# Early reads of adapter numbers, and a last tile finished by halves of sequences

**Profiler page.** How to read it: one execution, slowest core, us unless ns; L and a number is a source line. 1 busy time by engine, 2 the same in 40 slices (tenths; PEclk the granted TensorE clock), 3 DMA queues, 4 the chain that set the end, 5 groups by cost and what they waited for, 6 DMA issues and landing times.

```text
span 446.1 us, 7538 instructions
## 1 busy us (share of the span) xinstructions
PE 434.4 (97%) x2615; PEld 365.7 (82%) x2615; DVE 299.6 (67%) x545; ACT 191.4 (43%) x364; POOL 144.3 (32%) x193
## 2 busy tenths in 40 slices
PE   8998999999999999999997999999999999999995
PEld 8998989888888888787886888888888888888874
DVE  7933765678778876676642676695576669985645
ACT  4823222566666654543421354444454444333200
POOL 0113322289476450120020575553224002233100
PEclk9999999999999999999999999999999999999999
DMA  7998996355536544996577576561115068999622
GB/s 250 424 375 277 356 349 220 147 211 192 213 132 246 190 165 155 342 374 204 188 214 272 188 249 219 152 208 49 47 48 183 12 207 261 358 322 379 237 95 95
DMA packets 37463, 98.16 MB, mean 220 GB/s; under 512 B 4500, under 2 KB 10420, under 8 KB 36020
## 3 DMA queue, kind: packets, MB, share of 16 engines
q1 hardware_dynamic: 31444, 78.71, 50.4%
q0 software_dynamic: 5440, 18.94, 12.5%
q10 hardware_dynamic: 544, 0.07, 0.1%
HBM read 79.93 MB, written 17.78 MB: 219 GB/s over the span
## 4 chain that ended last, share of the span: by engine, by line
PE 85%; DMA 8%; issue 2%; DVE 2%; ACT 1%; POOLq 1%; SPq 1%; POOL 0%; ACTq 0%
PE bk L1516 15%; PE bk L1518 15%; PE bk L1517 15%; PE bk L1776 7%; PE bk L1697 4%; PE bk L1699 4%; PE bk L1698 4%; PE bk L1744 4%; PE bk L1609 4%; PE bk L1611 3%; PE bk L1610 3%; PE bk L1438 3%; DMA toep<-k_dram 3%; DMA k_dram<-k_sb 2%; DMA we_sb<-we 1%
## 5 line engine op out<-in xcount | busy, mean ns | idle before, releaser
L1516 PE MATMUL bk<-y_hi,w_hi 128*128 128x512 f32 x308 | 120.8, 392 | 0.4 <-ACT both_sb L1208 0.3
L1517 PE MATMUL bk<-y_lo,w_hi 128*128 128x512 f32 x308 | 119.9, 389 | 0.0
L1518 PE MATMUL bk<-y_hi,w_lo 128*128 128x512 f32 x308 | 119.9, 389 | 0.0
L1516 PEld LDWEIGHTS bk<-y_hi,w_hi 128*128 128x128 f32 x308 | 57.8, 188 | 14.0 <-issue 2.1
L1518 PEld LDWEIGHTS bk<-y_hi,w_lo 128*128 128x128 f32 x308 | 57.8, 188 | 12.0
L1517 PEld LDWEIGHTS bk<-y_lo,w_hi 128*128 128x128 f32 x308 | 57.8, 188 | 11.8
L753 DVE TENSOR_TENSOR w_lo<-stage,w_hi 128x512 fp32r<-128x512 f32 (+1 forms) x44 | 29.4, 668 | 41.9 <-ACT w_hi L1148 41.8
L1349 POOL TENSOR_TENSOR sums<-stage 128x256 f32<-128x256 f32 x22 | 18.2, 825 | 77.8 <-DMA stage<-wgu 66.2
L1379 POOL DMA_DIRECT2D mb<-aw_dram x40 | 21.6, 541 | 66.7 <-issue 35.0
L1776 PE MATMUL bk<-uy,toep 128*128 x256 | 39.1, 314 | 2.1 <-DMA toep<-k_dram 2.0
L1776 PEld LDWEIGHTS bk<-uy,toep 128*128 128x128 f32 x256 | 37.1, 191 | 4.2 <-issue 2.5
(11 more groups left out here) (143 smaller groups left out, 726.7 us busy)
## 6 DMA issues: line engine op xcount, KB each, us to landing
stage<-wgu SPq DMA_DIRECT2D x22, 512.0 KB, 3.3
ds<-ds_dram SPq DMA_DIRECT2D x22, 512.0 KB, 4.8
mb<-aw_dram POOLq DMA_DIRECT2D x40, 272.0 KB, 4.0
toep<-k_dram SPq DMA_DIRECT2D x16, 512.0 KB, 5.7
mby<-aw_dram POOLq DMA_DIRECT2D x24, 272.0 KB, 5.6
ds_dram<-wd_pair SPq DMA_DIRECT2D x11, 512.0 KB, 2.8
dw<-ws_dram SPq DMA_DIRECT2D x21, 256.0 KB, 6.8
we_sb<-we SPq DMA_DIRECT2D x5, 1024.0 KB, 9.8
```

The lines of the kernel that those rows point to most:

```text
L1516: pe.matmul(bank[:, :], w_hi[:, f % 2, w, rows], y_hi[:, y, c, :], start=(start and c == 0), stop=False, skip_group_check=True)
L1517: pe.matmul(bank[:, :], w_hi[:, f % 2, w, rows], y_lo[:, y, c, :], start=False, stop=False, skip_group_check=True)
L1518: last = pe.matmul(bank[:, :], w_lo[:, f % 2, w, rows], y_hi[:, y, c, :], start=False, stop=(c == 1), skip_group_check=True)
```

**Timings so far.**

| | before |
|---|---|
| median of 3 runs | 449.14 us (448.29 to 449.48) |
| profiled execution, its own time | 447.73 us |
| span of the profiled execution | 446.1 us |
| PE busy | 434.4 us, 97% |
| DVE busy | 299.6 us, 67% |
| ACT busy | 191.4 us, 43% |
| POOL busy | 144.3 us, 32% |
| chain that ended last | PE 85%, DMA 8%, issue 2%, DVE 2% |
| granted TensorE clock, mean | 0.999 |

**Reference program.**

```python
x = x + ffn(s4d(x, lens))                        # silu(y Wg^T) * (y Wu^T), then Wd^T
w = weight[ids]                                  # ids: one adapter of 8 for each sequence
u = einsum('bsi,boi->bso', x, w)
logits = einsum('bsd,ed->bse', u, route_w)       # top 1 of 8 experts
h  = einsum('bsd,erd->bser', u, A)
wh = one_hot(top1) * top1_value * h
x  = x + einsum('bser,eor->bso', wh, Bw)
```

**Change tried.** GpSimd reads the numbers of tile 0's groups 2 and 3 into registers before it waits for `z_done`. The last three down steps of tile 3 run for each half of the sequences apart, so that a half's z, routing and transposition can start while the other half's down products run. The last tile has buffers of its own for the split routed values. The five products that nothing reads go away. The first of the four results is copied out of PSUM by ScalarE and added by GpSimd; the other three stay with VectorE. Each store writes one contiguous block of DRAM instead of rows of 256 values; the host's rearrangement follows.

```diff
-WARM_PRODUCTS = 5
+        last_hi = sb("last_hi", [P, TILE], F32R, r_uy + 24576)
+        last_lo = sb("last_lo", [P, TILE], F32R, r_uy + 26624)
...
+        END_STEPS = (22, 23, 24)
+        def half_tokens(rows, a):
+            return rows.rearrange("p (h b) -> p h b", b=BT)[:, :, a * BT // 2:(a + 1) * BT // 2]
...
-                sp.wait_ge(end_out, i + 1)
-                sp.dma_start(out[last + 2 * k:last + 2 * k + 2, :, a * HALF:(a + 1) * HALF].rearrange("c p d -> p c d"),
-                             out_half[:, i, :, :]).then_inc(last_out, 16)
+                if i == 0:
+                    sp.wait_ge(end_out_a, 1)
+                else:
+                    sp.wait_ge(end_out, i)
+                sp.dma_start(out[last + i], out_half[:, i, :, :].rearrange("p c t -> p (c t)")).then_inc(last_out, 16)
...
-            dve_end_x1(dve, *END_X1[0])
+            dve_end_x1(dve, 0, 0)
             dve_wht(dve, 2)
-            for c in range(C):
-                dve_out(dve, 2, c)
-            for c, seq in END_X1[1:]:
-                dve_end_x1(dve, c, seq)
+            dve_end_x1(dve, 0, 1)
+            dve_out(dve, 2, 0)
+            dve_out(dve, 2, 1)
+            dve_end_route(dve, 0)
+            dve_end_x1(dve, 1, 0)
+            dve_end_lo(dve, 0)
+            dve_end_x1(dve, 1, 1)
+            dve_out(dve, 2, 2)
+            dve_end_route(dve, 1)
+            dve_out(dve, 2, 3)
+            dve_end_lo(dve, 1)
+            dve_end_result(dve, 0, 1)
+            dve_end_result(dve, 1, 0)
+            dve_end_result(dve, 1, 1)
...
             for a in range(2):
                 tok = slice(a * HALF, (a + 1) * HALF)
-                act.wait_ge(end_wht_ps, a + 1)
-                act.wait_ge(o_done, (NT - 1) * C)
-                act.activation(wht_hi[:, tok], [s_ps, z_ps][a][:, 0:HALF], ACT.Copy).then_inc(end_wht, 1)
+                if a == 0:
+                    act.wait_ge(end_wht_ps, 1)
+                else:
+                    act.wait_ge(end_o, 1)
+                    act.activation(out_half[:, 0, :, :].rearrange("p c t -> p (c t)"), end_bank(0, 0)[:, :], ACT.Copy).then_inc(end_copied, 1)
+                    act.wait_ge(end_wht_ps, 2)
+                act.activation(last_hi[:, tok], [s_ps, z_ps][a][:, 0:HALF], ACT.Copy).then_inc(end_wht, 1)
...
+            def adapters(t, g):
+                first = t * BT + g * GB
+                return [pool.value_load(id_row[0:1, b:b + 1], min_val=0, max_val=E - 1) for b in range(first, first + GB)]
+            def gather(t, g, ids=None):
                 slot, arrived, _ = group_mb(t, g)
-                for j in range(GB):
-                    b = t * BT + g * GB + j
-                    e = pool.value_load(id_row[0:1, b:b + 1], min_val=0, max_val=E - 1)
+                for j, e in enumerate(ids or adapters(t, g)):
                     pool.dma_start(slot[:, j, :, :], aw_dram[:, bass.ds(e * (C * Z), C * Z)].rearrange("p (c z) -> p c z", c=C)).then_inc(arrived, 16)
...
             gather(0, 1)
+            ahead = [adapters(0, g) for g in (2, 3)]
             pool.wait_ge(z_done, 1)
-            gather(0, 2)
+            gather(0, 2, ahead[0])
             pool.wait_ge(z_done, 2)
-            gather(0, 3)
+            gather(0, 3, ahead[1])
...
+            pool.wait_ge(end_copied, 1)
+            pool.wait_ge(end_x1, 2)
+            pool.tensor_tensor(rows, rows, x, ALU.add).then_inc(end_out_a, 1)
...
+        def pe_end_down(pe, a, c, steps):
+            if a:
+                pe.wait_ge(end_x1, c + 1)
+            for step in steps:
...
+                for i in range(len(DOWN_PAIRS[g])):
...
+                    hi, lo = (half_tokens(v[j % 3][:, i, :], a) for v in (dh_hi, dh_lo))
+                    pe.matmul(out_ps, w[:, 0, d], hi, start=False, stop=False, skip_group_check=True)
+                    pe.matmul(out_ps, w[:, 0, d], lo, start=False, stop=False, skip_group_check=True)
+                    last = pe.matmul(out_ps, w[:, 1, d], hi, start=False, stop=True, skip_group_check=True)
...
-            for step in (22, 23, 24):
-                pe_down_step(pe, step, (0,))
+            pe_end_down(pe, 0, 0, END_STEPS)
             pe_wht(pe, 2, 1)
-            pe_down_step(pe, 22, (1,))
+            pe_end_down(pe, 0, 1, END_STEPS)
             pe_out(pe, 2, 0)
             pe_out(pe, 2, 1)
-            pe_down_step(pe, 23, (1,))
+            pe_end_z23(pe, 0)
+            pe_end_z(pe, 0, 0)
+            pe_end_z(pe, 0, 1)
+            pe_end_down(pe, 1, 0, END_STEPS)
+            pe_end_z23(pe, 1)
+            pe_end_wht(pe, 0)
+            pe_end_down(pe, 1, 1, END_STEPS[:1])
+            pe_end_z(pe, 1, 0)
+            pe_end_down(pe, 1, 1, END_STEPS[1:])
             pe_out(pe, 2, 2)
+            pe_end_z(pe, 1, 1)
             pe_out(pe, 2, 3)
-            pe_end(pe, "z23", 0, 0)
-            pe_end(pe, "z23", 1, 0)
-            pe_down_step(pe, 24, (1,))
+            pe_end_out(pe, 0, 0)
+            pe_end_wht(pe, 1)
+            pe_end_out(pe, 0, 1)
+            pe_end_out(pe, 1, 0)
+            pe_end_out(pe, 1, 1)
```

More of the change, by code:

```diff
@@ L268, in build @@
         o_done, out_ready, route = sem("o_done"), sem("out_ready"), sem("route")
+        end_down, end_copied, end_out_a = sem("end_down"), sem("end_copied"), sem("end_out_a")
         end_x1, end_zs, end_wh, end_wht_ps = sem("end_x1"), sem("end_zs"), sem("end_wh"), sem("end_wht_ps")
@@ L359, in ds_at @@
             return j % 4, 16 * (d * (6 if j % 4 < 2 else 5) + j // 4 + 1)
-        END_X1 = [(0, slice(0, BT)), (1, slice(0, BT // 2)), (1, slice(BT // 2, BT))]
+        END_STEPS = (22, 23, 24)
         END_CHUNKS = (2, 3, 0, 1)
[L364 to L367, removed]
+        def half_tokens(rows, a):
+            return rows.rearrange("p (h b) -> p h b", b=BT)[:, :, a * BT // 2:(a + 1) * BT // 2]
         def end_bank(a, k):
@@ L565, in _ @@
             for i in range(4):
-                a, k = divmod(i, 2)
-                sp.wait_ge(end_out, i + 1)
-                sp.dma_start(out[last + 2 * k:last + 2 * k + 2, :, a * HALF:(a + 1) * HALF].rearrange("c p d -> p c d"),
-                             out_half[:, i, :, :]).then_inc(last_out, 16)
+                if i == 0:
[3 more added lines that the diff above has]
+                sp.dma_start(out[last + i], out_half[:, i, :, :].rearrange("p c t -> p (c t)")).then_inc(last_out, 16)
             sp.wait_ge(out_done, 16 * 3 * C)
@@ L617, in dve_x1, with dve_end_x1 @@
             dve.tensor_tensor(x, [down_even, down_odd][t % 2][c][:, :], x, ALU.add).then_inc(x1_done, 1)
-        def dve_end_x1(dve, c, seq):
-            dve.wait_ge(down_done, 2 * len(DOWN) - 3 * (1 - c))
+        def dve_end_x1(dve, a, c):
+            dve.wait_ge(end_down, 2 * a + c + 1)
             dve.wait_ge(down_added, 4)
-            x, down = (v.rearrange("p (h b) -> p h b", b=BT)[:, :, seq] for v in (x1[1][:, c, :], down_ps["odd"][c][:, :]))
+            x, down = half_tokens(x1[1][:, c, :], a), half_tokens(down_ps["odd"][c][:, :], a)
             dve.tensor_tensor(x, down, x, ALU.add).then_inc(end_x1, 1)
@@ new lines, in dve_down_pairs, with dve_end_route @@
+            dve_end_x1(dve, 0, 1)
[12 more added lines that the diff above has]
+            dve_end_result(dve, 1, 1)
+        def dve_end_route(dve, a):
+            dve.wait_ge(end_zs, a + 1)
+            dve_pick(dve, (NT - 1) * 2 + a, end_z[a])
+            dve.wait_ge(wht_ps, (NT - 1) * 2)
+            if a:
+                dve.wait_ge(end_wht_ps, 1)
+            dve_weigh(dve, end_z[a]).then_inc(end_wh, 1)
@@ new lines, in dve_end_lo, with dve_end_result @@
+        def dve_end_lo(dve, a):
+            tok = slice(a * HALF, (a + 1) * HALF)
+            dve.wait_ge(end_wht, a + 1)
+            dve.tensor_tensor(last_lo[:, tok], [s_ps, z_ps][a][:, 0:HALF], last_hi[:, tok].bitcast(F32), ALU.subtract).then_inc(end_whtlo, 1)
+        def dve_end_result(dve, a, k):
+            dve.wait_ge(end_o, 2 * a + k + 1)
+            rows, sums_ = (v.rearrange("p (c h b) -> p c h b", c=2, h=H) for v in
+                           (out_half[:, 2 * a + k, :, :].rearrange("p c t -> p (c t)"), end_bank(a, k)[:, :]))
+            x = x1[1][:, 2 * k:2 * k + 2, :].rearrange("p c (h b) -> p c h b", b=BT)[:, :, :, a * BT // 2:(a + 1) * BT // 2]
+            dve.tensor_tensor(rows, sums_, x, ALU.add).then_inc(end_out, 1)
@@ L1120, in _ @@
             dve_down_pairs(dve)
-            for step, a, k in END_DVE:
-                dve_end(dve, step, a, k)
         def act_wht(act, t):
@@ L1372, in sums_of_wd @@
                 pool.tensor_tensor(s4, a12, s2, ALU.subtract).then_inc(ws_sums, 1)
-            def gather(t, g):
+            def adapters(t, g):
+                first = t * BT + g * GB
+                return [pool.value_load(id_row[0:1, b:b + 1], min_val=0, max_val=E - 1) for b in range(first, first + GB)]
+            def gather(t, g, ids=None):
                 slot, arrived, _ = group_mb(t, g)
-                for j in range(GB):
```

(64 more changed lines are left out.)

**Effect.** The kernel now needs 0.69% less time.

The changed kernel took 445.56 us (median of 20 executions) beside 448.72 us before: ratio 0.9931, interval 0.9913 to 0.9949, or 3.1 us less (2.3 to 3.9).

What follows compares the result with a forecast made beforehand. The prediction took TensorE to bound the kernel at both places. 2.2 us from tile 0's wait and 1.6 us from the tail, 3.8 us together, take 449.1 to 445.3 us, range 443.7 to 447.5 us.

Steps and rivals of the forecast that it cites:

- 2.2 us from tile 0's wait: Tile 1's down product: TensorE's 2.24 us wait for tile 0's last gathered block is covered, and 2.2 us reach the end.
- 1.6 us from the tail: End of the last tile: 1.4 us less on TensorE and 0.2 us less from less crowded stores.
- the eighth issue comes some 4 us earlier, which covers the wait: Tile 0's gather: with numbers in registers, GpSimd issues the last of eight transfers 4 us earlier, covering TensorE's 2.24 us wait.
- VectorE's last result follows the last product as before ...; the stores go out less crowded, 0.2 us less: Kernel's end: VectorE's last result still follows the last product, at 0.71 us for one; stores give 0.2 us less.
- 2.5 us removed: Tail: the second half's down products fill TensorE's 1.33 us routing wait and replace five unused products of about 1.2 us.
- 0.3 for the narrower products: Tail: cutting 30 products of 512 columns into 60 of 256 costs 60 x 0.12 - 30 x 0.23 = 0.3 us.
- 0.7 and 0.4 for two waits: Tail, TensorE: 0.7 us waiting for the second half's routing, 0.4 us more for its split, VectorE also having tile 2's results.
- the 1.4 that it states: Tail: TensorE's stated net gain in us, after the narrower products and the two waits are taken from 2.5 us.
- the risk that they cost as much as whole ones: Tail: 60 half-width products at a whole one's 0.23 us would add 6.6 us, giving 451.9 us; slower overall had chance 0.05.

**Why the prediction was right, and where it was not.**

The forecast was 445.3 us, 3.8 us less: 2.2 us from tile 0's wait and 1.6 us from the tail. The measured 445.56 us lies beside it, but the parts are not those of the forecast.

The main cause of the measured gain is the wait for tile 0's last gathered blocks. With GpSimd's reads moved and nothing else changed, the kernel took 3.9 us less (2.4 to 5.3); with the tail changed and nothing else, 0.2 us less (1.4 less to 1.1 more); both together measured 3.1 us less (2.3 to 3.9).

The step "the eighth issue comes some 4 us earlier, which covers the wait" was half right. From the first to the last of the eight issues it was 8.4 us and is now 4.4 us, as forecast. Counted from the start of group 2's products, the eighth is issued 4.5 us earlier, but it lands only 1.7 us earlier: it takes 8.8 us from issue to landing instead of 6.0. So the wait shrinks from 2.24 to 0.56 us, not to nothing: 1.7 us instead of 2.2. From 228 to 232 us the gathers and the down weights' loads now keep the DMA engines 95% busy, from 232 to 236 us 99%. That this is what holds the eighth up is argued; no run took the loads away.

What the forecast left out at this place is the clock. In two of the three profiles of kernels with late reads (each number just before its transfer) the granted TensorE clock fell from 2.4 to 1.2 GHz during the wait (2.36 and 2.60 us long) and stayed there for 3.4 us; group 3's products took 2.05 us instead of 1.17 us. From their start to the twentieth product of the down product behind them it was 6.92 and 7.05 us, against 5.54 to 5.56 us in the other four profiles: such a fall cost 1.4 to 1.5 us beyond the wait. In the profile of before, with a wait of 2.24 us, the clock did not fall, so the rows that the forecast was built on showed the cheap case. In the three profiles with early reads, waits of 0.46 to 0.73 us, it did not fall there either. The Trainium skill's page "TensorE: Matmul & The Clock Gate", Part 1, says that an idle TensorE is put to half rate. The two profiles with the fall agree with it, at 0.50 of full speed; the one of before, idle for 2.24 us, does not show it.

The executions are in line with this. The mean granted clock was 0.996 or less in 11 of 23 executions of before, with a median of 449.8 us, against 447.7 us of the other 12. It was so in 8 of 12 with the tail alone changed, in 1 of 6 with the reads alone moved, and in 2 of 20 of the changed kernel. Most of the gain does not hang on the clock: the changed kernel's other 18 executions have a median of 445.4 us, 2.3 us less than those 12 of before. As an estimate, (11/23 - 2/20) more falls, at 1.4 us from the traces or at the whole 2.1 us between the two medians of before, give 0.5 to 0.8 us; with 1.7 us from the wait that makes 2.2 to 2.5 us of the measured 3.1 (2.3 to 3.9). The mean clock doesn't tell where it fell: the profile with the first result on VectorE has its mean of 0.996 from a fall at 39 us, just behind another wait of TensorE, of 1.95 us, and far ahead of this one. No run kept the wait and held the clock up, so the clock's share is argued and not shown, and whether anything is missing beside it stays open.

The tail's forecast of 1.6 us failed at one step: "VectorE's last result follows the last product as before ...; the stores go out less crowded, 0.2 us less", after which the sum stopped. Up to there it was close. Its own terms, 2.5 us removed less 0.3 for the narrower products and 0.7 and 0.4 for two waits, give 1.1 us less on TensorE and not the 1.4 that it states; with the 0.2 of the stores that is 1.3 us for the tail, and 445.6 us in all. Counted from the last down product over the whole width, TensorE's last product came 1.1 us earlier, and the last store landed 1.3 us earlier. The terms offset each other, though. The two waits came to 0.2 us each, 0.7 us less in all than forecast. The products cost more than the 0.3 us: by their starts, with the waits taken off, the 60 half-width ones took 0.6 us more than the 30 whole ones, and the products with the gathered blocks and the expansions, now in smaller groups, 0.8 us more. The half-width ones ran 0.12 us apart within a group, so the risk that they cost as much as whole ones did not arise.

What took the tail's gain back is that the barrier at the end waits for GpSimd too. The change gave GpSimd an addition at 437.2 us, and its closing drain, 7.0 us from there, ended at 444.1 us, 1.3 us after SyncE was done. That returned the whole gain: it is 25.2 us from the last down product over the whole width to the end in both kernels. Two opposite edits show it. With the first result added by VectorE instead, the tail fell to 24.0 us and the kernel to 444.1 us; with one useless late addition on GpSimd put into the old kernel, its tail grew to 27.5 us and its time by 2.3 us (1.2 to 3.4). The tail's lengths lie behind tile 0's wait, so the clock there has no part in them.

That the total came out so close is luck: a cost that was left out, GpSimd's drain, took back the tail's part; and the reads, alone, gave 3.9 us (2.4 to 5.3) where 2.2 were forecast, in part probably by way of the clock. A smaller thing stays open: between the two places the changed kernel's trace has a new wait of 0.6 us for down weights, and the kernel with the tail alone one of 0.7 us. With the reads alone, and with the first result on VectorE, it is 0.2 and 0.3 us; the kernel before has none of 0.15 us or more. None of the runs looked for its cause.

**What to carry to other kernels.**

Before giving an engine work near the end, ask when that engine's own closing drain will be over; on GpSimd here it was 5.7 us after its last addition, so even an addition whose result nothing reads lengthened the kernel. When a wait of TensorE like this one (2.24 to 2.60 us) is priced, look whether the clock fell in it in other executions too; one profile may show the cheap case. And do not price a transfer by its issue alone: here the last of eight was issued 4.5 us earlier and landed 1.7 us earlier, while the DMA engines were 95% to 99% busy.

**What the hardware showed that was not expected.**

GpSimd's closing drain took 8.37 us after the last gather in the kernel before (9.53 us with the reads alone moved, 9.72 us in the changed kernel without GpSimd's late work). When its last work was a 128x512 addition of 1.28 us, the drain took 6.96 to 6.98 us from the start of that addition, in three traces alike. VectorE's drain after its last addition of 0.69 us took 0.73 us.

The view of waits names TensorE's sequencer as what SyncE waited for in the barrier at the end. In the changed kernel TensorE's drain was over at 439.8 us, 4.3 us before GpSimd's, which came last.
